# Attention and FFN on eight cores: order of the table, stack and image transfers on one queue

**Trace summary.** One profiled execution on the slowest core, in us unless ns is written; L12 is line 12 of the kernel. 1 busy time (PEld: TensorE's weight loads), 2 busy tenths in 40 slices (PEclk: granted clock), 3 DMA queues, 4 the chain that ended last, 5 costly groups with the idle time before them and its releaser, 6 DMA issues.

```text
span 89.6 us, 3021 instructions; the slowest of 8 cores (87.9 to 89.6 us)
## 1 busy us (share of the span) xinstructions
PE 81.5 (91%) x1221; PEld 46.6 (52%) x1221; DVE 69.0 (77%) x221; ACT 58.1 (65%) x91; POOL 28.0 (31%) x62
## 2 busy tenths in 40 slices
PE   5999999999998986999999599999999899999930
PEld 2434744446334423476446285456575697855920
DVE  4782489997999929989989689989957605885760
ACT  0556764475989892488896388896769960068710
POOL 7606897999910010010082030070014330000000
PEclk9999999999999999999999999999999999999999
DMA  2860288868870878552468870000100000000003
GB/s 21 164 176 7 19 132 134 90 201 161 211 130 7 42 92 226 175 79 24 107 146 51 195 54 14 2 11 2 33 4 0 16 24 0 0 0 0 0 0 117
DMA packets 8858, 6.42 MB, mean 72 GB/s; under 512 B 2876, under 2 KB 8604, under 8 KB 8844
## 3 DMA queue, kind: packets, MB, share of 16 engines
q1 hardware_dynamic: 8508, 6.03, 38.1%
q10 hardware_dynamic: 336, 0.20, 0.7%
HBM read 4.60 MB, written 1.48 MB: 68 GB/s over the span
## 4 chain that ended last, share of the span: by engine, by line
PE 44%; DMA 19%; DVE 19%; ACT 6%; SPq 5%; issue 3%; DVEq 0%; POOL 0%
DVE ps_max L1072 10%; DMA bias_tab<-bias_line_dram 9%; PE ps_out L703 8%; PE ps_max L573 7%; DMA q_image<-parts 7%; PE ps_exp L668 6%; ACT probs L883 5%; PE ps_max L612 4%; DMA q_stack<-shift_rows 4%; PE ps_exp L675 2%; PE ps_max L843 2%; PE ps_misc L703 2%; SPq L480 2%; SPq L490 2%; PE ps_max L712 2%
## 5 line engine op out<-in xcount | busy, mean ns | idle before, releaser
L1072 DVE CUSTOM_DVE_ANT_0 ps_max<-ps_max,bias_tab 128x512 f32<-128x512 f32 x64 | 42.8, 706 | 4.8 <-PE ps_max L612 2.4
L883 ACT ACTIVATE probs<-ps_exp 128x1024 f32<-128x1024 f32 x32 | 32.5, 1024 | 9.5 <-PE ps_exp L675 9.1
L612 PE MATMUL ps_max<-k_stack,q_stack 96*32 96x512 bf16 x256 | 27.2, 384 | 1.9 <-DVE maxes L1072 1.6
L668 PE MATMUL ps_exp<-q_stack,k_stack 116*32 116x512 bf16 x256 | 26.5, 381 | 1.2 <-DMA q_stack<-shift_rows 0.9
L675 PE MATMUL ps_exp<-band_tab,bc_bits 96*32 96x128 bf16 (+4 forms) x256 | 19.3, 240 | 0.0
L703 PE MATMUL ps_out<-probs,v_sb 128*32 128x256 f32 (+1 forms) x200 | 18.4, 404 | 0.0
L612 PEld LDWEIGHTS ps_max<-k_stack,q_stack 96*32 96x32 bf16 x256 | 7.7, 93 | 14.8 <-DVE maxes L1072 10.1
L1269 POOL CAST shift_parts<-maxes 128x8 bf16<-128x8 f32 x8 | 1.5, 190 | 33.5 <-issue 17.4
L668 PEld LDWEIGHTS ps_exp<-q_stack,k_stack 116*32 116x32 bf16 x256 | 9.1, 95 | 5.1 <-DMA q_stack<-shift_rows 1.8
L675 PEld LDWEIGHTS ps_exp<-band_tab,bc_bits 96*32 96x32 bf16 x256 | 9.2, 97 | 3.5
L1072 DVE DVE_READ_ACCUMULATOR2_ANT maxes<- 128x1 f32 x64 | 8.9, 140 | 0.0
(11 more groups left out here) (141 smaller groups left out, 108.7 us busy)
## 6 DMA issues: line engine op xcount, KB each, us to landing
bias_tab<-bias_line_dram SPq DMA_DIRECT2D x8, 128.0 KB, 4.9
k_stack<-k_image SPq DMA_DIRECT2D x6, 96.0 KB, 3.2
q_stack<-q_image SPq DMA_DIRECT2D x12, 48.0 KB, 3.0
band_tab<-band_line_dram SPq DMA_DIRECT2D x6, 60.0 KB, 5.6
band_tab<-band_line_dram SPq DMA_DIRECT2D x3, 120.0 KB, 3.0
w_sb<-weights SPq DMA_DIRECT2D x2, 128.0 KB, 5.1
y<-y_sb SPq DMA_DIRECT2D x2, 128.0 KB, 1.9
q_stack<-qconst SPq DMA_DIRECT2D x1, 216.0 KB
```

The lines of the kernel that those rows point to most:

```text
L612: mm = pe.matmul(ps_max[n % 2][c * CHUNK:(c + 1) * CHUNK, :], q_stack[0:MAX_ROWS, 2 * p + a, first:first + CHUNK], k_stack[0:MAX_ROWS, p, ...
L668: pe.matmul(ps_exp[e % 2][c * CHUNK:(c + 1) * CHUNK, a, :], k_stack[0:EXP_ROWS, p, first:first + CHUNK], q_stack[0:EXP_ROWS, 2 * p + a, :] ...
L883: nc.scalar.activation(probs[g % 2][:, p % 2, :, kb, :], ps_exp[e % 2][:, :, :], ACT.Exp).then_inc(exped, 1)
L1072: nc.vector.tensor_tensor_reduce(ps_max[n % 2][:, :], ps_max[n % 2][:, :], window, 1.0, -3.0e38, ALU.add, ALU.max, maxes[p % 2][:, a, qb:q ...
```

**Starting point.**

| | us |
|---|---|
| median of 3 runs (lowest, highest) | 91.34 (91.25, 91.73) |
| the profiled execution | 91.39 |
| its span, slowest core | 89.6 |
| PE busy | 81.5 (91%) |
| DVE busy | 69.0 (77%) |
| ACT busy | 58.1 (65%) |

**Reference program.**

```python
x = x + attn(layernorm(x))   # 16 heads of 8 channels, L = 512, DIM = 128
#   scores = q k^T / sqrt(8) + rel_bias[bucket(k - q)];  softmax;  times v;  wo, bo
x = x + ffn(layernorm(x))    # r = sigmoid(W_r xr); k = relu(W_k xk)^2; out = r * (W_v k)
#   xr, xk = mixes of each row with the row before it
```

**Change tried.** The tables of pairs 2 and 3 (counted from 0) are issued around the K images of the last pairs, ahead of the stacks of pair 2. The stacks of pair 3 follow those of pair 2 directly, and the Q images of the last four pairs come after them. The last band group, heads 8 to 15, is split into heads 8 to 11 and 12 to 15; the new group is issued after the shift rows of pair 5.

```diff
-BAND_HEADS = (range(0, 4), range(4, 8), range(8, HEADS))
+BAND_HEADS = (range(0, 4), range(4, 8), range(8, 12), range(12, HEADS))
...
             load_band(0)
+            load_tab(FIRST_PAIRS)
             for part in range(PARTS):
                 write_image(part, 1, NEXT_CHANNELS, P, image_written)
+            load_tab(FIRST_PAIRS + 1)
             sp.wait_ge(next_image_written[1], 16 * PARTS)
             load_k_stack(FIRST_PAIRS)
             sp.wait_ge(q_zeroed, 1)
             sp.wait_ge(next_image_written[0], 16 * PARTS)
             load_q_stacks(FIRST_PAIRS)
-            load_tab(FIRST_PAIRS)
+            load_k_stack(FIRST_PAIRS + 1)
+            load_q_stacks(FIRST_PAIRS + 1)
             for part in range(PARTS):
                 write_image(part, 0, NEXT_CHANNELS, P, image_written)
-            load_k_stack(FIRST_PAIRS + 1)
-            load_q_stacks(FIRST_PAIRS + 1)
-            load_tab(FIRST_PAIRS + 1)
             load_q_const(range(FIRST_PAIRS, PAIRS))
             load_band(1)
...
                 elif p == FIRST_LOADED + 2:
                     sp.dma_start(wo_packed[:, :, :], wo_rows).then_inc(wo_loaded, 16)
+                elif p == FIRST_LOADED + 3:
+                    load_band(3)
```

**Outcome.** New time over old: 1.0259, so slower.

| | before | after |
|---|---|---|
| median (lowest, highest), us | 91.44 (91.25, 91.73) | 94.25 (92.99, 94.84) |
| ratio to before, 95% interval | | 1.0259 [1.0153, 1.0364] |
| the profiled execution, us | 91.39 | 94.22 |
| spans of the cores, us | 87.9 to 89.6 | 87.4 to 92.4 |

The kernel became slower by about 2.6%, 2.4 us (1.5 to 3.6% by the interval); the ratio leaves out one slow run, 94.84 us, that the median of after still holds. The cores now lie 5 us apart where they lay 1.7 us apart.

What follows compares the result with a forecast made beforehand. It took the kernel as bound, where the change acts, by a chain of loads feeding the row maxima. 1.70 us less about 0.6 us gave 1.1 us: from 91.34 to 90.2 us, between 89.5 and 91.5 us.

Steps and rivals of the forecast that it cites:

- the fourth pair's wait for its table: VectorE's fourth-pair maxima: 1.70 us wait for the bias table, taken as lost by the whole pipeline, removed by earlier issue.
- about 1.1 us of it would be left at the fifth pair: Whole kernel: 1.70 us less about 0.6 us for the fifth pair, just in time, and the third pair's stacks.
- The third pair's Q stacks start perhaps 0.2 us later: Third pair's Q stacks: a start perhaps 0.2 us later, counted with the fifth pair in the 0.6 us taken off.
- The way to slower that was named: 2.66 us queue stall falls on later Q images; fifth pair starts about 0.6 us later, time 91.9 us; slower 0.13.
- the prediction's own figures (32.42, 2.7 and 4.9 us): Fifth pair's table: issued at 32.42 us before, 2.7 us later if the stall comes, and taking 4.9 us.

**Why the prediction was wrong.**

The main cause: two bias tables of 128 KB each, issued ahead of the third pair's stacks on the same queue, made those stacks land late, and TensorE stood still for them, up to 3.7 us. With the tables moved and nothing else, the kernel took 1.0243 times the time before; with everything but the tables moved, 0.9937 times; with the whole change but tables of 16 rows in place of 128, 0.9878 times. The whole change took 1.0259 times.

- That the fourth pair's wait for its table, 1.70 us on the slowest core, would go, and that about 1.1 us of it would be left at the fifth pair: right where the stacks came in time. After the change no core waits for that table. With the two tables cut to 16 rows, core 1, the slowest before, went from its second pair's first maximum (20.38 us, 20.37 before) to its fifth pair's in 17.70 us in place of 18.76. That the whole gain of that run was 1.2%, 1.1 us, as forecast for the change, is in part luck: the same core gained another 1.05 us between the fifth pair and the seventh, where before TensorE had waited 0.9 us for shift rows (the maxima on their way back into the stack), and the prediction had no such term. Which part of the change took that wait away isn't shown.
- "The third pair's Q stacks start perhaps 0.2 us later": this is the step that failed. It counts a later start and leaves the landing as it was. The issue moved by 0.75 us on core 7 (20.51 to 21.26 us) and by 0.9 us in the mean of the cores. But from issue to landing the third pair's Q stacks took 5.4 us (mean of the cores' medians) after 2.4 us before, and up to 7.15 us on core 7, the slowest. The third pair's first maximum moved from 26.74 to 28.49 us in the mean of the cores and from 26.33 to 29.65 us on core 7. With tables of 16 rows, one core issued these stacks 1.3 us later still, at 22.54 us, and there was no wait at all.
- The prediction looked at the pair whose wait went away, not at how little time the third pair's stacks had to spare. Before, on the slowest core, they were issued from 20.46 us and the pair's first maximum started at 26.21 us, 5.75 us later; the 7.15 us of after are longer than that. The fourth pair's table meanwhile was issued at 19.72 us on core 7 and took 8.0 us, so it lay ready at 27.7 us, where it is wanted at about 32 us when nothing holds the pipeline up (32.10 us on one core with tables of 16 rows).
- What came on top: the wait left TensorE idle, and on four of the cores its granted clock fell to half, 1.2 GHz, while it took up the work again. With the clock down, core 7 took 7.23 us for the third pair's eight maxima; with eight matmuls of zeros put into the hole the mean clock of every core stayed at 0.989 or more, a core whose stacks landed in 6.4 us took 5.32 us for these maxima, and the kernel 1.0146 times the time before. The time is that of the slowest core, so the worst of eight waits and its clock count, not their mean.
- The way to slower that was named, a stall of the queue at the Q images that makes the fifth pair's stacks and table late, did not come: on the slowest cores they were issued at 31.28 and 32.57 us after 31.01 and 32.42 us. On core 2 the table did go out 3.1 us later (33.08 after 29.95 us), but no core waited for the fifth pair's stacks or table. By the prediction's own figures (32.42, 2.7 and 4.9 us) this table would have landed at 40.0 us, 0.9 us after 39.13 and not about 0.6.

The Trainium skill, "DMA: Bandwidth & Descriptors", section "Queues, rings and completion order", says that SyncE's transfers share one ring on each of the core's DMA engines and that an engine takes descriptors in ring order. The trace agrees: the third pair's Q stacks landed in 2.2 us (mean of the medians) behind tables of 16 rows and in 5.4 us behind full ones, with the same issues in the same order.

Open: the tables cut to 16 rows lose bytes and packets together (0.23 MB and 448 packets over the span), so which of the two holds the queue up wasn't told apart. On core 0, which had no wait, the second early table landed at 24.5 us, against 27.7 us on core 7, and the stacks close behind it, in 3.0 us; why its tables moved faster isn't known.

**What to carry to other kernels.**

Before an early issue is moved ahead of others on one queue, ask of each transfer that it overtakes how long before its use it lands, and count what overtakes it, bytes and packets, not the length of the issue. Where the transfer engines are already 60 to 90% busy, as here from 13 to 27 us before the change, moving a load forward can move the later ones back, so order the queue by when each is needed. On a program of several cores look at the spread of the cores too: a change that shortens one core by 2.0 us, as core 0 here, can still lose on the slowest one.

**What the runs showed of the hardware.**

The issue rows of a queue say little about when the data arrive: issues of 0.81 and 0.78 us for two Q stacks went with landings of 7.0 to 7.15 us in the changed kernel (core 7) and of 2.4 to 2.6 us in the kernel before (core 1).

The granted clock did not follow the length of the wait alone. Core 4 of the changed kernel waited 2.6 us and kept 1.00 in the windows from 25 to 41 us; core 5 waited 2.1 us and had 0.84 from 25 to 29 us and 0.74 from 29 to 33 us. From its first maximum of the third pair to that of the fourth, core 4 took 5.41 us (29.00 to 34.41) and core 5 6.90 us (28.02 to 34.92). The Trainium skill, "TensorE: Matmul & The Clock Gate", Part 1, describes a gate that is throttled by default and that activity releases; the 0.50 of core 7 from 29 to 33 us, after its hole, and the 1.00 that core 0 kept from 25 to 37 us with matmuls of zeros in its own, agree.
